# A graph network's attention on one core: the fourth tile's transpose moved, x's rows issued later, one of three copies of x made on chip

## The edit

VectorE transposes the exponentials of the fourth tile (i = 3) before that tile's adjacency transposes; elsewhere the order stays. SyncE issues the load of x's rows for batch j + 2 at tile 6, where it was tile 4. The first half's attention is split into 12, 10 and 10 steps over tiles 4, 5 and 6, where it was 12, 14 and 6. From the second batch on, the second of the three copies of x is no longer loaded: it holds the rows of the opposite two partition groups, and ScalarE copies them from `x_nat`, 64 partitions at a time, after the exponentials of tiles 3 and 4.

```diff
@@ SyncE
-                    if i in (1, 2, 3) and 0 < j < B:
+                    if i in (1, 3) and 0 < j < B:
                         sp.wait_ge(h_part, (j - 1) * 2 * Q + Q + i + 1)
                         load_rep(j, i - 1)
...
-                    if i == 4 and j + 2 < B:
+                    if i == 6 and j + 2 < B:
                         if j > 0:
                             sp.wait_ge(x_used, j * 2)
                         load_x(sp, j + 2, range(Q))
@@ TensorE, attend
                     if half == 0 and s > 0 and t == 0:
-                        pe.wait_ge(rep_in[s - 1], (j + 1) * Q * 16)
+                        if s == 2 and j > 0:
+                            pe.wait_ge(opposite_ready, j * 2)
+                        else:
+                            pe.wait_ge(rep_in[s - 1], (j + 1) * Q * 16)
@@ TensorE, batches 1 to 7
                     if i == 5:
-                        attend(j, 0, 12, 26)
+                        attend(j, 0, 12, 22)
...
                     if i == 6:
                         aggregate(j - 1, 0, HT, T)
-                        attend(j, 0, 26, C)
+                        attend(j, 0, 22, C)
@@ ScalarE
+            def copy_opposite(j, a):
+                act.wait_ge(h_part, (j - 1) * 2 * Q + Q + 3)
+                act.wait_ge(x_in[j % RING], (j // RING + 1) * Q * 16)
+                if j == 1:
+                    act.wait_ge(rep_in[1], Q * 16)
+                nc.scalar.copy(x_rep[a * 2 * S:(a + 1) * 2 * S, 1, :, 0:F], x_nat[(1 - a) * 2 * S:(2 - a) * 2 * S, j % RING, :, 0:F]
+                               ).then_inc(opposite_ready, 1)
...
                     exp_of_scores(j, i)
+                    if i in (3, 4):
+                        copy_opposite(j, i - 3)
@@ VectorE
+                    if i == 3:
+                        transpose_p(j, i)
                     if nxt or i < T - 1:
                         for m in turns[j * T + i]:
                             transpose_adj(m)
-                    transpose_p(j, i)
+                    if i != 3:
+                        transpose_p(j, i)
```

More of the change, by code:

```diff
@@ L160, in gnn_kernel @@
         rep_in = [sem(f"rep_in{g}") for g in range(Q - 1)]
+        opposite_ready = sem("opposite_ready")
         out_done = [sem(f"out_done{g}") for g in range(2)]
```

## The program it belongs to

```python
# x: (8, 1024, 128), adj: (8, 1024, 1024), float32
Xp = x @ W_a
A = Xp @ Xp.T                                # per graph
mag = norm(A, axis=2, keepdims=True)
A = A / (mag * mag.T)
e = where(A >= 0, A, -0.2 * A)
att = softmax(where(adj > 0, e, -9e15), axis=2)
x1 = layernorm(x + elu(att @ x + bias0))
out = layernorm(x1 + adj @ (x1 @ weight) + bias1)
```

## Where the time went without the edit

| what | before |
|---|---|
| median of 3 runs | 455.79 us (454.99 to 456.32) |
| profiled execution | 456.91 us, span 455.1 us |
| PE (TensorE) busy | 412.3 us, 91% of the span |
| DVE (VectorE) busy | 382.1 us, 84% |
| ACT (ScalarE) busy | 249.7 us, 55% |
| POOL (GpSimd) busy | 104.1 us, 23% |
| HBM read, written | 84.15 MB, 4.19 MB |
| chain that ended last | PE 57%, DVE 27%, ACT 6%, no wait shown 6% |

### One profiled run, no edit

One profiled execution on the slowest core, in us unless ns is written; L12 is line 12 of the kernel. 1 busy time (PEld: TensorE's weight loads), 2 busy tenths in 40 slices (PEclk: granted clock), 3 DMA queues, 4 the chain that ended last, 5 costly groups with the idle time before them and its releaser, 6 DMA issues.

```text
span 455.1 us, 13560 instructions
## 1 busy us (share of the span) xinstructions
PE 412.3 (91%) x5585; PEld 324.7 (71%) x5585; DVE 382.1 (84%) x856; ACT 249.7 (55%) x410; POOL 104.1 (23%) x161
## 2 busy tenths in 40 slices
PE   8698898899989999799988999899999999979972
PEld 7587786867967697767966588776978577657631
DVE  1478899988899998998898988997899979988823
ACT  2285655664546664566547655476646645426242
POOL 0202011311014411260112510252112710132162
PEclk9798999999999999999999999999999999989987
DMA  6959269995897769996999969997698559951311
GB/s 191 233 190 248 90 170 243 248 252 158 222 245 210 213 177 263 239 239 177 239 233 220 204 178 263 254 231 180 198 249 219 187 152 223 244 128 48 95 46 46
DMA packets 90749, 89.24 MB, mean 196 GB/s; under 512 B 8256, under 2 KB 82496, under 8 KB 90688
## 3 DMA queue, kind: packets, MB, share of 16 engines
q1 hardware_dynamic: 89712, 87.92, 80.0%
q10 hardware_dynamic: 976, 0.46, 0.4%
HBM read 84.15 MB, written 4.19 MB: 194 GB/s over the span
## 4 chain that ended last, share of the span: by engine, by line
PE 57%; DVE 27%; ACT 6%; issue 6%; POOL 1%; DMA 1%; SPq 0%; DVEq 0%; POOLq 0%
PE h_ps L399 17%; PE bank_u L413 15%; DVE masked L784 6%; DVE p_t L794 6%; DVE adj_t L805 5%; PE s_ps L369 3%; PE s_ps L376 3%; PE s_ps L375 3%; ACT score L571 3%; PE s_ps L379 3%; PE bank_e L320 2%; DVE masked L778 2%; PE bank_e L350 2%; DVE h L846 2%; PE bank_e L413 2%
## 5 line engine op out<-in xcount | busy, mean ns | idle before, releaser
L575 ACT ACTIVATE masked<-masked,neg_max 128x1024 f32<-128x1024 f32 x64 | 73.6, 1150 | 80.5 <-DVE neg_max L784 80.5
L399 PE MATMUL h_ps<-x_rep,p_t 32*128 32x129 f32 x3072 | 100.6, 276 | 7.2 <-issue 7.2
L413 PE MATMUL bank_u<-adj_t,x 128*128 128x512 f32 x224 | 102.1, 603 | 3.7 <-ACT x L598 3.4
L784 DVE CUSTOM_DVE_ANT_0 masked<-score,masked 128x1024 f32<-128x1024 f32 x64 | 80.0, 1250 | 29.2 <-ACT score L571 28.6
L399 PEld LDWEIGHTS h_ps<-x_rep,p_t 32*128 32x128 f32 x3072 | 92.4, 188 | 16.9 <-issue 15.5
L571 ACT ACTIVATE score<-s_ps 128x1024 f32<-128x1024 f32 x64 | 65.4, 1022 | 56.9 <-PE s_ps L379 44.0
L805 DVE STREAM_TRANSPOSE adj_t<-adj_quad 128x1024 f32<-128x1024 f32 x64 | 78.1, 1228 | 1.9 <-DMA adj_quad<-in_adj_dram 1.7
L794 DVE STREAM_TRANSPOSE p_t<-masked 128x1024 f32<-128x1024 f32 x64 | 77.7, 1214 | 0.6
L413 PEld LDWEIGHTS bank_u<-adj_t,x 128*128 128x128 f32 x224 | 41.7, 194 | 49.2 <-issue 44.4
L712 POOL TENSOR_SCALAR var_eps<-mv 128x4 f32<-128x4 f32 x32 | 9.5, 297 | 210.3 <-DVE mv L835 210.0
L778 DVE TENSOR_SCALAR masked<-adj_nat 128x1024 f32<-128x1024 f32 x64 | 44.0, 688 | 7.1 <-DMA adj_nat<-in_adj_dram 2.4
(11 more groups left out here) (100 smaller groups left out, 516.6 us busy)
## 6 DMA issues: line engine op xcount, KB each, us to landing
adj_nat<-in_adj_dram SPq DMA_DIRECT2D x64, 512.0 KB, 6.7
adj_quad<-in_adj_dram SPq DMA_DIRECT2D x256, 128.0 KB, 4.2
x_rep<-in_x_dram SPq DMA_DIRECT2D x96, 128.0 KB, 4.8
x_nat<-in_x_dram SPq DMA_DIRECT2D x30, 128.0 KB, 5.0
out_dram<-z SPq DMA_DIRECT2D x56, 64.0 KB, 1.8
out_dram<-x1b SPq DMA_DIRECT2D x6, 64.0 KB, 1.7
x_nat<-in_x_dram ACTq DMA_DIRECT2D x2, 128.0 KB, 3.2
b_sb<-in_L_gnn_bias_dram SPq DMA_DIRECT2D x2, 64.0 KB, 5.7
```

The costliest lines, as they stand in the source:

```text
L399: mm = pe.matmul(h_ps[:, a, 0:F + 1], p_t[group, half, (a + s) % Q * T + t, :], rows_x, start=(c == 0), stop=(c == C - 1))
L413: mm = pe.matmul(dst[:], x1[:, m, :], adj_t[:, (j * 2 + half) % RING, m, :], start=(m == 0), stop=(m == T - 1))
L575: nc.scalar.activation(masked[:, i % 2], masked[:, i % 2], ACT.Exp, scale=-1.0, bias=neg_max[:, j % 2, i:i + 1]).then_inc(exp_ready, 1)
L784: nc.vector.tensor_tensor_reduce(masked[:, i % 2], score[:, kept(i)], masked[:, i % 2], -1.0, TOP, ALU.add, ALU.min, neg_max[:, j % 2, i:i ...
```

## Timing with the edit

The kernel now needs 1.7% less time.

The changed kernel takes 448.15 us as the median of six runs (447.87 to 449.36); the kernel before took 456.06 us in the same comparison. The ratio is 0.9833, with a 95% interval of 0.9804 to 0.9862: faster, by 7.9 us. In a later comparison the changed kernel took 448.11 us again, but the kernel before only 451.71 us (447.37 to 458.72): a gain of 3.6 us, with a ratio of 0.9942 (0.9903 to 0.9982). A third comparison put the kernel before at 452.67 us. So the gain usually seen is nearer 4 than 8 us. Medians here are over all runs, ratios over the fast ones alone (at most 1.5% above the fastest of their kernel), and the profiled execution of the kernel before, 456.91 us, is a slow one by that rule. The changed kernel's own time is steady; the kernel before scatters from run to run, and why it does is part of the answer.

A forecast was written before the change was run, and what follows sets the result against it. The prediction took TensorE to bound the kernel where the change acts. Of 8 us (fourth tile) + 7.5 us (fifth tile) it counted 12 as kept: 455.8 - 12 = 443.8 us, range 438.5 to 451 us.

The forecast's parts named there:

- TensorE starts the attention behind the fourth tile 1.2 us sooner, worth 8 us in seven batches.: Fourth tile, order of transposes turned round: TensorE starts the attention about 1.2 us sooner in seven batches, some 8 us.
- The fifth tile's wait of 2.07 us is the third copy of x coming late.: Fifth tile: TensorE's 2.07 us stop before its last 18 short matmuls, read as a late transfer of x's third copy.
- The term of 7.5 us: Six waits of TensorE inside the attention with no named releaser, 7.5 us; most of it was to go.
- The new split of the attention, 12, 10 and 10 steps, takes the fifth tile (i = 5) out of the wait.: Fifth tile: its attention stops before the third copy of x is needed, helping to remove most of 7.5 us.
- The copies cost next to nothing.: Two ScalarE copies per batch, each near 1.15 us: the first costs about nothing, the second perhaps 0.3 us.
- The loads of x that are issued two tiles later may come too late for the next batch.: Counter-case: x's rows late for the next batch's transposes, with 16 us of copies between score and mask; near 460 us.
- the forecast of 12 us: Gain counted as kept out of 8 + 7.5 us, as VectorE takes up part of what TensorE gains.

## Review

### Why the time came out in the range, and which steps were wrong

The main cause of the gain is a lighter load on the DMA engines: TensorE hardly runs out of instructions any more, and VectorE no longer waits for the adjacency rows that its mask reads. The profile of before is of a long execution, 456.91 us, where its later medians are 452.67 and 451.71 us, so it shows more of this than is usual. In it TensorE stood still five times for 0.5 us or more within the attention with no semaphore to blame: 0.61, 1.05, 2.07, 0.92 and 2.56 us. (One more such stop, of 0.72 us near the end, stands in every profile.) Each long batch, a batch being one of the eight graphs, is longer by about its stop: with 1.05, 2.07 and 0.92 us of it they take 52.17, 53.30 and 52.27 us, where an undisturbed one takes 51.18.

TensorE's matmuls and weight loads, counted in the order of the program, are its records here. The stops lie at records 1,985, 4,801, 6,337, 7,617 and 10,433, and every distance between them is a multiple of 256. The DMA queue q8, of the kind "instruction", moved 44 packets of 16,384 B; TensorE has some 11,300 records, 257 per packet. At all five stops a packet of this queue was done 1.3 to 1.7 us before TensorE went on. That TensorE waited for this packet is read from these times and places; no semaphore shows it. For the stop at 244.32 us the DMA view of the kernel before shows the packet. From 230.8 to 243.8 us none appears, while the data queue q1 alone takes over 100% of the 16 engines' time:

```profile
q1 hardware_dynamic: 2703, 2.98, 111.3%
```

and from 243.8 to 246.4 us there is one:

```profile
q1 hardware_dynamic: 597, 0.56, 108.2%
q8 instruction: 1, 0.02, 3.1%
```

It was done at 245.11 us by its own record, and TensorE went on at 246.39. In the changed kernel the packet with the same place in the list was moved at 236.2 us, ahead of need, and no stop of 0.5 us or more is left in the attention. The Trainium skill's page "Advanced Engine Details and Errata", section "ISA Cache", gives a line of an engine's instruction cache as 16KB, 256 instructions. The trace agrees, with 16,384 B per packet and stops that lie multiples of 256 records apart.

That the load did it is shown from both sides. With only the second copy of x made by ScalarE, and everything else as before, the kernel took 446.43 us against 452.67 on its chip, and its batches 2 to 6 took 51.16 to 51.19 us each, where those of before took 51.18 to 53.30. With the whole change but the copy loaded again it took 450.59 us, and a stop of 1.86 us came back. The profiles agree, those of the kernel before and of seven other executions between 444.8 and 451.4 us. Three are of kernels that load all copies: before, before with the transpose moved alone, and the whole change with the copy loaded again. In these VectorE waits 2.4, 4.5 and 2.1 us for the mask's adjacency rows, and TensorE's stops without a releaser, but for the one near the end, are 7.5, 2.2 and 2.4 us in sum. In the five profiles with the second copy made on chip no wait for these rows is listed, and those stops are 1.0 us in sum at most. The lines of the kernel before:

```profile
DVE masked L778 <- DMA adj_nat<-in_adj_dram: 2.4, 5, 1.0
PE h_ps L399 <- issue: 7.5, 6, 2.6
```

With the copy by ScalarE alone only the second has a counterpart:

```profile
PE h_ps L403 <- issue: 1.0, 2, 0.7
```

The third copy of x was not late in the kernel before. For the batch with the stop at 244.32 us its four transfers were issued by 232.2 us and landed within 8.7 us, thus by 240.9 us:

```profile
L229 SPq DMA_DIRECT2D x_rep<-in_x_dram x4: 451/452/1639, 229.5 to 232.2; - x4
DMA to landing us min/median/max: 6.1/6.7/8.7
```

Point by point:

- *TensorE starts the attention behind the fourth tile 1.2 us sooner, worth 8 us in seven batches.* Wrong in what the wait is worth. It shrank as forecast, from 1.46 to 0.34 us, but it was not worth its length. With the old order put back in the changed kernel the time rose by 2.0 us, 450.14 for 448.11, and a batch by 0.23 us. VectorE sets the pace there: it is busy 7.13 of the 7.20 us from 230.0 to 237.2 us, and 5.96 of the next 6.10. TensorE's earlier start turned into waits of 0.73 and 1.25 us for VectorE. The rows for this stood in the profile of before: VectorE was busy 7.89 of 8.10 us in the same tile. In the kernel before, the moved transpose alone gave more, 447.68 us for 452.67, but its undisturbed batch too was only 0.23 us shorter; its profile has fewer long stops, one instead of five, at the same 84.15 MB read, and why is not shown.
- *The fifth tile's wait of 2.07 us is the third copy of x coming late.* Wrong as to the cause. That copy had landed by 240.9 us, and TensorE stopped at 244.32. Nor was it next in line: a step has 8 matmul records (80 for ten steps), so the copy's two steps are the last 16 of the tile, while 18 were left at this stop and 21 at the one of 1.05 us. "issue" named no releaser, and with the copy loaded in the changed kernel a stop at the same record number as that of 2.56 us fell between two score matmuls. The copy that is no longer loaded had landed still earlier, by 233.7 us, so its bytes were not taken from the stretch of the stop itself. The remedy still held, since the packet came late under the load on the same DMA engines. The term of 7.5 us was about right in size: before and the kernel with the copy alone differ by 9.4 us in their profiles (455.1 and 445.7 us of span), all of it in disturbed batches and in the last, where a lower clock and one long mask operation followed the stop; their medians on one chip differ by 6.2 us.
- *The new split of the attention, 12, 10 and 10 steps, takes the fifth tile (i = 5) out of the wait.* Wrong, and it cost time. It moved 0.89 us per batch into tile 6, where TensorE works without a pause, and freed tile 5 of work where it waits for VectorE anyway. With the old split 12, 14, 6 and the rest of the change the kernel took 442.51 us, with batches of 50.97 us for 51.84; that is 5.6 us less than the whole change, which was timed at 448.15 and 448.11 us in other comparisons.
- *The copies cost next to nothing.* Right: 1.05 us each, in ScalarE's free time; the batch with the copy alone is as long as the undisturbed one before, 51.18 us.
- *The loads of x that are issued two tiles later may come too late for the next batch.* They didn't: the batches of the changed kernel agree within 0.04 us. What the later issue is worth by itself was not run.

So the forecast of 12 us became 7.9, and 3.6 in the later comparison, because the sum counted a wait at its length where another engine set the pace, and took the split for a help; with the old split the change gained 10.2 us on its chip (442.51 for 452.67). The range held since the relief for the DMA engines was real, and in part by luck: the reasons given for two of the steps were wrong, and the fault of the split lay within its width.

One difference lies ahead of all this. In the eight profiles the first scores begin at 18.5 to 18.9 us in the five with the moved transpose and at 19.9 to 20.1 us in the three without it, though nothing that runs before them was changed. That is 1 us of the 7.6 between the spans of before and after. Most of it is TensorE's clock: from 17.5 to 18.1 us the granted clock was 0.50, the lower level, in the three and 1.00 in the five, and the eight matmuls ahead of the first scores took 1.94 us in the three and 1.06 to 1.07 us in the five. TensorE had stood 3.07 us before them in all eight; why the clock fell sooner in the three is not shown.

### What to carry to other kernels

When TensorE stops at an "issue" with no releaser, compare the number of its records between such stops and look at the instruction packets in the same stretch: if the distances are multiples of one number, the engine most likely waits for its own program, and fewer bytes on the DMA engines at that time are worth a run. A wait is worth its length only if no other engine is busy throughout the stretch that follows it. Work is best moved out of the stretch in which its engine never pauses into one in which it waits, and each such move is worth a run of its own.

### What the runs showed of the hardware

More time can go after a stop than in it. In the last batch of the profiled execution of the kernel before TensorE stood from 398.64 to 401.20 us, and from 402.11 us its granted clock was 0.50, the lower of its two levels (1.2 of 2.4 GHz), for 3.41 us:

```profile
398.64:401.20 2.56, 0.00 (x0) 0.00 (x1) 2.50 (x4) 1.20 (x2) 0.00 (x0) 1.00 1.03 229
402.11:405.52 3.41, 3.41 (x22) 2.73 (x15) 1.78 (x9) 0.55 (x1) 1.96 (x4) 0.50 0.61 172
```

The changed kernel and the one with the copy alone have no such fall in this place, nor has the changed kernel with the copy loaded again, which stopped there for 1.86 us. One mask operation right after it took longer, too:

```profile
406.03 3.05 DVE L784 CUSTOM_DVE_ANT_0 masked<-score,masked 128x1024 f32<-128x1024 f32 x1 [1.76 <-ACT score L571]
```

Its median is 1.22 us; the cause of the 3.05 us is not known. From the first score to the end, the last batch took 89.55 us before, 85.42 us with the copy alone and 85.46 us with the whole change: 4.1 of the 7.6 us between the spans of before and of the whole change.

The copy across partitions by ScalarE, from one half of 64 partitions to the other, took 1.04 to 1.05 us for 64 x 1,024 elements in all fourteen cases of the changed kernel.
